# Sixteen sequences through nine transformer stages: the token embedding and the linear attention rewritten

### What is the reference?

```python
# embedding: x (16, 128, 192)
y = depthwise_conv(x, dw_w, taps=7, padding=3)       # along the 128 patches, per channel
y = y @ pw_w.T + pw_b                                # 192 -> 192
y = relu(layernorm(y, eps=1e-6) * ln_g + ln_b)
h = concat([cls_tok, y], axis=1)                     # (16, 129, 192)

# linear attention, 12 heads of 16 channels, on xn = layernorm(h)
q, k, v = split(xn @ qkv_w.T)
q, k = relu(q) + 0.25, relu(k) + 0.25                # 0.25 is the scale of a head
num = q @ (k.T @ v)                                  # per head
den = q @ k.sum(axis=tokens)                         # per head
h = h + (num / (den + 1e-6)) @ proj_w.T + proj_b
```

### What was edited?

Both functions are rewritten without loops, every step written out.

In the embedding, TensorE convolves only half 0 of the channels (7 matmuls of a step). Half 1 is done on VectorE: one multiplication by tap 0 (L460 of the changed kernel) and six multiply-and-adds (L464), each waiting for the one before. The two matmuls that average over channels and the subtraction of the mean go away: the mean over the output channels is taken out of the weights and the bias once, ahead of the loop. The last multiplication, by the inverted deviation, moves from VectorE to GpSimd (L331). Buffers are doubled (`centred` tripled), convolutions run two steps ahead and projections one. The small weights are loaded ahead of `x`. The scratch tensors are written from a source of eight rows, so that a piece is 6,208 bytes rather than 776; for this GpSimd fills eight rows rather than one.

In the linear attention a step is one item rather than a pair. Projections of k and v and of q run two items ahead; GpSimd copies nothing; `v1` has one column of ones, so that 97 columns come out, and VectorE spreads the sum over a head while it masks (`key_sum`). q, the denominators, the numerators and the output have a PSUM bank each. ScalarE adds epsilon to the denominators.

```diff
-        empty = st.sb("empty", [BLK, 1, ROW])
+        empty = st.sb("empty", [BLK, 1, RUN, ROW])
...
+                    runs = slots_of(experts, k) // RUN
+                    sp.dma_start(dram[name + "_xs"].rearrange("(p b r) f -> p b (r f)", p=BLK, r=RUN),
+                                 empty[:].rearrange("p a r f -> p a (r f)").broadcast_to(
+                                     [BLK, runs, RUN * ROW])).then_inc(sem["emptied"], 16)
...
+                for s in range(STEPS):
+                    pool.wait_ge(sem["rstd_ready"], s + 1)
+                    if s >= 2:
+                        pool.wait_ge(sem["h_ready"], 2 * (s - 1))
+                    pool.tensor_tensor(normed[:, s % 2], centred[:, s % 3],
+                                       rstd[:, s % 2].unsqueeze(1).broadcast_to([HALF, 2, COLS]),
+                                       ALU.mult).then_inc(sem["normed_ready"], 1)
...
                 def project(s):
-                    pe.wait_ge(conv_ready, s + 1)
+                    pe.wait_ge(sem["conv_ready"], s + 1)
+                    pe.wait_ge(sem["tap_done"], (s + 1) * TAPS)
...
+                for s in range(STEPS + 2):
+                    if s < STEPS:
+                        copy_centred(s)
+                        square(s)
+                    if s + 2 < STEPS:
+                        copy_conv(s + 2)
+                    if 1 <= s <= STEPS:
+                        deviation(s - 1)
+                    if s >= 2:
+                        gain(s - 2)
...
+                def convolve(s):
+                    out = conv[:, s % 2, 1, :].rearrange("p (b n) -> p b n", b=G)
+                    if s >= 2:
+                        dve.wait_ge(sem["y_done"], s - 1)
+                    dve.tensor_scalar(out, x[:, 1, items(s), 0:PATCHES], taps[:, 1, 0:1], None,
+                                      ALU.mult).then_inc(sem["tap_done"], 1)
+                    for k in range(1, TAPS):
+                        dve.wait_ge(sem["tap_done"], s * TAPS + k)
+                        dve.scalar_tensor_tensor(out=out, in0=x[:, 1, items(s), k:k + PATCHES],
+                                                 scalar=taps[:, 1, k:k + 1], in1=out, op0=ALU.mult,
+                                                 op1=ALU.add).then_inc(sem["tap_done"], 1)
...
+                for s in range(STEPS):
+                    if s + 2 < STEPS:
+                        convolve(s + 2)
+                    invert(s)
...
-        v1 = st.sb("v1", [65, PAIR, 2, 2, 2, HALF])
+        v1 = st.sb("v1", [65, 2, 2, 2, HALF + 1])
...
+                    for j in range(2):
+                        for c, n in enumerate(KEYS):
+                            mm = pe.matmul(kv_ps[:, j, :], k[0:n, b % 2, c, j * HALF:(j + 1) * HALF],
+                                           v1[0:n, b % 2, c, j], start=(c == 0), stop=(c == 1))
...
+                for b in range(ITEMS):
+                    if b + 2 < ITEMS:
+                        project_k_v(b + 2)
+                    if b + 1 < ITEMS:
+                        sum_keys(b + 1)
+                    if b + 2 < ITEMS:
+                        project_q(b + 2)
+                    project(b)
+                    if b + 1 < ITEMS:
+                        attend(b + 1)
...
+                for b in range(ITEMS):
+                    divide(b)
+                    if b + 2 < ITEMS:
+                        read_k(b + 2)
+                    if b + 1 < ITEMS:
+                        mask_heads(b + 1)
+                    if b + 2 < ITEMS:
+                        read_q(b + 2)
+                    add_item(b)
```

More of the change, by code:

```diff
@@ L311, in embed_tokens, with items @@
+        sem = {n: st.sem(n) for n in names}
+        h_items = h[:].rearrange("p j (b n) -> p j b n", n=N)
+        def items(s):
+            return slice(s * G, (s + 1) * G)
         with st.block() as block:
@@ L334, in _ @@
[L334 to L340, removed]
+                pool.memset(ones[:], 1.0).then_inc(sem["consts"], 1)
@@ L342, in _ @@
             @block.tensor
             def _(pe):
[L344 to L347, removed]
                 def convolve(s):
[L350 to L355, removed]
+                    if s >= 2:
+                        pe.wait_ge(sem["conv_ready"], s - 1)
@@ L366, in _ @@
+                pe.wait_ge(sem["weights_ready"], 3)
                 project(0)
[L368 to L381, removed]
+                for s in range(STEPS):
+                    if s + 2 < STEPS:
+                        convolve(s + 2)
+                    if s + 1 < STEPS:
@@ L448, in _ @@
-                steps(dve, STEPS, step)
+                for s in range(STEPS):
+                    if s + 2 < STEPS:
+                        convolve(s + 2)
+                    invert(s)
 def linear_attention(nc, dram, h, xn):
@@ L514, in _ @@
             def _(pool):
[L515 to L522 removed]
+                pool.memset(eps[:], 1e-6).then_inc(sem["ones_ready"], 1)
+                pool.memset(v1[:, :, :, :, HALF:], 1.0).then_inc(sem["ones_ready"], 1)
             @block.tensor
@@ L539, in _, with project_k_v @@
-                project_k_v(0)
-                def step(s, first, last):
-                    if not first:
-                        pe.wait_ge(h_ready, 2 * s)
+                pe.wait_ge(sem["ones_ready"], 2)
+                def project_k_v(b):
+                    if b:
+                        pe.wait_ge(sem["k_ready"], b)
+                        pe.wait_ge(sem["v_ready"], b)
+                    for c, (c0, n) in enumerate(QCUT):
+                        for j in range(2):
+                            mm = pe.matmul(k_v_ps[:, c, 0:2 * D], xn[:, j, b * N + c0:b * N + c0 + n],
+                                           w_qkv[:, j, D:3 * D], start=(j == 0), stop=(j == 1))
+                    mm.then_inc(sem["k_v_done"], 1)
```

448 lines of the change are left out of this document (228 added, 220 removed).

### What does the profiler show before the change?

How to read it: one execution, slowest core, us unless ns; L and a number is a source line. 1 busy time by engine, 2 the same in 40 slices (tenths; PEclk the granted TensorE clock), 3 DMA queues, 4 the chain that set the end, 5 groups by cost and what they waited for, 6 DMA issues and landing times. The chain is left out here.

```text
span 2827.0 us, 32378 instructions
## 1 busy us (share of the span) xinstructions
PE 2253.8 (80%) x10192; PEld 1556.5 (55%) x10192; DVE 1444.2 (51%) x2290; ACT 1032.0 (37%) x2329; POOL 1135.3 (40%) x903
## 2 busy tenths in 40 slices
PE   6889553976688888888876559969996999945996
PEld 4545422754455555555544328845574767734775
DVE  1344431435289898989896544541144236531222
ACT  2300211321577777777763233321121113311210
POOL 0100045543398888888884100004033235323111
PEclk9788566985699999999997557959897879957998
DMA  9000212332011111111110000031022000051112
GB/s 239 21 1 0 74 50 74 111 112 80 31 46 46 46 46 46 46 46 46 46 46 1 23 10 1 1 78 46 18 65 77 1 0 1 2 153 57 34 34 74
DMA packets 91184, 136.37 MB, mean 48 GB/s; under 512 B 12809, under 2 KB 80537, under 8 KB 86102
## 3 DMA queue, kind: packets, MB, share of 16 engines
q1 hardware_dynamic: 76950, 108.90, 14.1%
q0 software_dynamic: 14080, 25.53, 2.7%
HBM read 91.14 MB, written 46.28 MB: 49 GB/s over the span
## 5 line engine op out<-in xcount | busy, mean ns | idle before, releaser
L1666 POOL TENSOR_TENSOR mamba_seen<-mamba_state,mamba_c_all 128x774 f32<-128x774 f32 x256 | 440.8, 1738 | 106.2 <-DVE mamba_state L1953 102.6
L1953 DVE TENSOR_TENSOR_SCAN mamba_state<-mamba_decay,mamba_inject_ps 128x774 f32<-128x774 f32 x256 | 450.2, 1759 | 20.0 <-ACT mamba_decay L1867 20.0
L1741 PE MATMUL mamba_y_ps<-mamba_seen,bimamba_ident 128*128 128x387 f32 x1024 | 376.3, 490 | 4.1 <-POOL mamba_seen L1666 3.9
L1867 ACT ACTIVATE mamba_decay<-mamba_dt,mamba_A 128x256 f32<-128x256 f32 x768 | 329.6, 499 | 8.2 <-DVE mamba_state L1953 7.8
L1939 DVE TENSOR_TENSOR mamba_inject_ps<-mamba_dtu,mamba_b_ps 128x774 f32<-128x774 f32 x256 | 248.0, 969 | 108.0 <-PE mamba_b_ps L1727 62.0
L1741 PEld LDWEIGHTS mamba_y_ps<-mamba_seen,bimamba_ident 128*128 128x128 f32 x1024 | 176.5, 192 | 94.9 <-POOL mamba_seen L1666 7.2
L2586 POOL TENSOR_TENSOR collab_keys<-collab_k_all,collab_mixing 108x1548 f32<-108x1548 f32 (+1 forms) x32 | 89.8, 2826 | 139.7 <-issue 82.3
L1302 DVE COPY geluexp_mlp_turned<-geluexp_mlp_turned_ps 128x768 f32<-128x768 f32 x40 | 38.3, 958 | 175.4 <-PE geluexp_mlp_turned_ps L1226 175.4
L1184 POOL DMA_INDIRECT geluexp_z<-geluexp_mlp_sent_rows,geluexp_mlp_rows x40 | 38.9, 972 | 189.8 <-DVE geluexp_mlp_sent_rows L1310 184.2
L1217 PE MATMUL geluexp_mlp_hid_ps<-geluexp_up,geluexp_mlp_xt 96*128 x320 | 112.3, 494 | 0.2 <-issue 0.2
L1184 POOL DMA_INDIRECT grouped_z<-grouped_mlp_sent_rows,grouped_mlp_rows x80 | 77.8, 972 | 79.6 <-DVE grouped_mlp_sent_rows L1310 56.8
(11 more groups left out here) (653 smaller groups left out, 4810.6 us busy)
## 6 DMA issues: line engine op xcount, KB each, us to landing
mamba_c_all<-mamba_c SPq DMA_DIRECT2D x32, 1032.0 KB, 5.5
grouped_xs<-embed_empty SPq DMA_DIRECT2D x1, 7760.0 KB, 36.3
grouped_mlp_rows<-grouped_xs SPq DMA_DIRECT2D x20, 388.0 KB, 3.4
grouped_x_tok<-grouped_z SPq DMA_DIRECT2D x16, 384.0 KB, 6.4
geluexp_up<-in_geluexp_up SPq DMA_DIRECT2D x1, 4608.0 KB, 25.6
geluexp_down<-in_geluexp_down SPq DMA_DIRECT2D x1, 4608.0 KB, 36.1
shared_xs<-embed_empty SPq DMA_DIRECT2D x1, 3880.0 KB, 52.4
geluexp_xs<-embed_empty SPq DMA_DIRECT2D x1, 3880.0 KB, 39.9
```

What stands on the lines that cost most here:

```text
L1666: pool.tensor_tensor(seen[:, s % SEEN_BUFS].rearrange("p (c n) -> p c n", c=IC), state[:, s % STATE_BUFS].rearrange("p (c n) -> p c n", c=IC),
L1741: mm = pe.matmul(y_ps[:, i, 0:PART], ident[:], seen[:, s % SEEN_BUFS, i * PART:(i + 1) * PART], start=False, stop=(n == STATES - 1))
L1867: ins = act.activation(decay[:, buf, c, :, a:b], by_item(dt[:, t % 2])[:, c, :, a:b], ACT.Exp, scale=A[:, back(t), c, n:n + 1])
L1953: dve.tensor_tensor_scan(flat[0], flat[1], flat[2], 0.0, ALU.mult, ALU.add).then_inc(sem["scanned"], 1)
```

### How fast was the old version?

| | us |
|---|---|
| three runs | 2824.55, 2825.51, 2836.91 |
| median | 2825.51 |
| the profiled execution, its own time | 2828.78 |
| its span | 2827.0 |
| embedding block, in the profile | 0 to 116.1 |
| layer norm of linear attention | 116.1 to 144.1 |
| linear attention block | 144.1 to 301.2 |

### Did it help?

New time over old: 0.9705, so faster.

| | before | changed kernel |
|---|---|---|
| median of four runs, us | 2827.26 | 2746.42 |
| lowest to highest | 2824.55 to 2836.91 | 2742.02 to 2756.88 |
| ratio, 95% interval | | 0.9705, 0.9677 to 0.9733 |
| first load behind the embedding, in the profile | 116.40 | 77.15 |
| first load behind the linear attention | 301.23 | 219.27 |

What follows compares the result with a forecast made beforehand. The prediction took TensorE as the limit in both stages before the change. From 2828.8 us it subtracted 42 (embedding) and 40 (linear attention), giving 2746.8; that profiled execution lay 3.3 above the median, so 2743.5, range 2733 to 2766.

Steps and rivals of the forecast that it cites:

- the line between two measured groups: Linear attention, sums over keys: a line through 1.47 us at 129 columns and 2.01 at 192 gives 1.2 for 97.
- the small groups: Linear attention, per item: q, output, and denominators with numerators, taken at 0.96 us each, 2.88 in all.
- the third rival: Linear attention: the clock falls to 0.84 as before, 108.8 us becomes 129.5, total 2764; chance 0.10.
- The tail: Embedding, after the last projection: 8 us without mean and subtraction, plus 1 for the ScalarE table load.
- The step: Embedding: a loop through ScalarE's copy and root and VectorE's inversion and taps takes 12.8 us for two steps, 6.4 each.
- the stretch: Embedding: time GpSimd's multiplication adds to VectorE's multiply-and-adds, taken as 1.15 us a step.
- The collision: Embedding: GpSimd's multiplication and VectorE's two-input multiply-and-adds block each other, costing between nothing and 1.15 us a step; 1.15 taken.
- the first rival: Embedding: VectorE and GpSimd do not collide in two-input operations; embedding ends at 71 us, total 2740; chance 0.14.
- the loop of 12.7: Embedding: the two-step loop through ScalarE and VectorE, forecast at 12.8 us with the 1.15 wait, 11.65 without.
- The zeros: Embedding: writing zeros beside it ends at some 60 us, between 49 at the fastest rate and 77 at the old; hidden.
- The second rival: Embedding: zeros become the bound; pieces at 197 GB/s end at 93 us, the embedding with them, total 2762; chance 0.10.
- Slower: Both stages: the clock stays at its lower level, 1.2 GHz; 4 us saved, 47 lost, total about 2868; chance 0.03.

### Why the prediction held

*The sum*: 42 and 40 us were forecast for the two parts, 39.25 and 42.71 came. The errors of 2.75 and 2.71 have opposite signs, so that 81.96 measured against 82 is luck. Each part by itself came within 3 us.

*Linear attention*: 116.8 forecast, 114.7 measured. The item was 6.58 instead of 6.8, by two terms: the sums took 1.17, which the line between two measured groups had right (1.2) and the 1.35 taken above it had not, and the small groups 0.86 to 0.89 where 0.96 was taken with their handover. Keys and values were 0.2 dearer, and front and tail took 9.4 rather than 8. No matmul waits in the middle and the clock was full, as forecast; the third rival fell.

*Embedding*: 74 forecast, 76.8 measured. The first projection began at 21.74 instead of 20.5: `x` landed 0.4 late, and the first 28 passes took 9.50, not the 8.48 of the earlier trace rows. From the first projection to the last 44.2 us passed instead of 43.1: the interval from third to fourth, 8.46 since the first inversion came late, was not foreseen and cost 2.1 more than a step, and the other six were 0.9 shorter together. The last projection began behind an idle time of 4.03 and ran partly at 1.2 GHz, 2.94 where 1.7 was taken. The tail was 1.1 shorter than taken. The step was right, 12.7 for two against 12.8, and so was its mechanism: undoing the order on ScalarE frees it. Its terms were off against each other: a multiply-and-add took 0.48 rather than 0.42, the stretch 0.94 rather than 1.15, and from convolution to projection 6.9 us passed rather than 7.25, from there to the next convolution but one 5.8 rather than 5.55.

*The collision*: its price was put between 0 and 1.15 and measured 0.94, so the first rival fell. But the step of reasoning was wrong. It rested on a fill ("the only pair in the trace that could collide did"), and a fill doesn't hold up a two-input operation (3.95 with it, 4.00 without). The rule of the Trainium skill (SBUF — State Buffer, Who interferes with whom), that a two-input operation contends with a GpSimd instruction that reads SBUF and not with one that only writes, agrees with both runs, 4.89 with a second multiplication and 3.95 with a fill. The long operation of the earlier trace rows has one input. By the same section of the Trainium skill operations of its kind can enter a mode that contends with GpSimd, and no run here isolates that. The stretch lies inside the loop of 12.7, as the prediction had it; what the pace would be without it was not measured, since the run that removed it put 0.69 in its place.

*The zeros*: 60 forecast as a middle of two rates, 49.5 measured, at the faster. Hidden either way. The middle was a guess between two bounds. The second rival, pieces at 197 GB/s, came out (200 GB/s, end at 94 where 93 was worked out) only when the pieces were made small again.

*Slower*: the rival's mechanism, TensorE at its lower clock, is real. It came with the items one after the other, with waits on top and in the linear attention alone. That it gave 2864 where the rival had 2868 is chance: the rival had both stages at 1.2 GHz and no waits.

### What carries over to other kernels?

On an in-order engine, look for an operation that waits for something late ahead of one whose input is ready: moving one line on ScalarE gave 4.7 us in the stage, where moving an operation out of a collision onto the busier engine gave 0.1 in two steps. Where two engines are balanced within half a microsecond a step (here 5.87 and 5.62), more buffers ahead of the dearer one bring back the idle time at the start. Look for the waits of TensorE first, since they can cost twice: with the items one after the other they came together with a granted clock of 0.73.

### What was not expected of the hardware?

After the same wait of 2.5 to 2.7 us ahead of the fourth projection (3.6 with the multiplication twice) the granted clock stayed at 2.4 GHz in four profiles and fell for a while in five. Where it fell, the fourth projection and the fifth lay 7.4 us apart instead of 5.9, and 8.6 in the run with the fill. The same stretch of the changed kernel and of the run with its embedding alone, where the embedding's text is the same, in the columns of the earlier trace rows:

```profile
40.00:50.00 10.00, 9.40 (x43) 6.88 (x44) 8.88 (x12) 4.64 (x10) 2.22 (x2) 1.00 0.95 392
```

```profile
40.00:50.00 10.00, 10.00 (x40) 7.26 (x39) 7.19 (x11) 4.19 (x10) 1.42 (x2) 0.83 0.93 380
```

So the text of the embedding doesn't decide it. The five that fell ran on one chip and three of the four that stayed on another; the chip of the fourth, the changed kernel's own, isn't on record. Whether the chip or chance decides is open.

Small pieces in an order that is contiguous for each partition ran slower than ones of the same size whose neighbours in memory come from neighbouring partitions, 200 GB/s against 245.
